# A new order of the work of a turn in the layers stage, on all engines

### Which function is being tuned?

```python
def attn_layer(x, Wqkv, qs, ksc, Wo):           # 16 heads of 64, window 32
    q, k, v = jnp.split(x @ Wqkv, 3, -1)
    ...
    q = l2norm(q) * qs
    k = l2norm(k) * ksc
    ...
    q = q * cos * scale + rotate_half(q) * sin * scale
    k = k * cos * inv + rotate_half(k) * sin * inv
    out = local_attention(q, k, v)              # scores, mask, softmax, weighing
    ...
    return out @ Wo

def ffn_layer(x, g, bln, W1, b1, W2, b2):
    mu = x.mean(-1, keepdims=True)
    var = ((x - mu) ** 2).mean(-1, keepdims=True)
    xn = (x - mu) / jnp.sqrt(var + 1e-05) * g + bln
    hg = xn @ W1 + b1
    a, gate = jnp.split(hg, 2, -1)
    return a * jax.nn.gelu(gate, approximate=False) @ W2 + b2
```

### What was edited?

Every engine's loop gets another order, and the turn's cut moves: layers run over turns 8 to 23 and no longer 7 to 22, with one more turn ahead of them. On TensorE the turn now begins with the key projection, the variance, output projection and second half of the hidden layer (`other`) of the turn before; then come key transposes, scores, value projection, transposes of p, and, at the end, the query transposes of tile i + 3. The waits that stand ahead of the scores move from the query transposes into the key transposes, and those ahead of the weighing move from the output projection into the query projection. The wait for `out_done` moves from `ln_spread` to `ln_variance`, and `output` waits for `centred` in place of `dev_done`. ScalarE and VectorE take the weighed values of tile i in turn i, and both rotations on VectorE are for tile i + 4. Work and data are the same.

```diff
--- before.py
+++ after.py
@@ -1051,8 +1051,8 @@
                     def _(sp):
                         pass
 
-                BEFORE = range(-4, 7)
-                TURNS = range(7, 23)
+                BEFORE = range(-4, 8)
+                TURNS = range(8, 24)
 
                 def tiles_to(final):
 
@@ -1092,7 +1092,7 @@
                             def next_weights(i):
                                 if final or turns is BEFORE:
                                     return
-                                if i == 7:
+                                if i == 8:
                                     sp.wait_ge(*done("tables_done", 6))
                                     load_scales(sp, L + 1)
                                 elif i == 11:
@@ -1144,6 +1144,8 @@
                                     pe.wait_ge(*done("k_read", t))
                                 u, o = t % TILES // QT, WIN + t % QT * P
                                 for x in range(2):
+                                    if x == 1 and a == 0:
+                                        weigh_may_start(t - 4)
                                     last = nc.tensor.matmul(ps[:, x, :], xa[:, u, o:o + P],
                                                             wqk[:, a * INNER + x * CH:a * INNER + (x + 1) * CH], start=True, stop=True)
                                 last.then_inc(N["qk"[a] + "_ready"], 1)
@@ -1162,14 +1164,16 @@
                                     last = nc.tensor.matmul(ps[:, x, :], xa[:, u, o:o + P], wv[:, x * CH:(x + 1) * CH], start=True, stop=True)
                                 last.then_inc(N["v_ready"], 1)
 
-                            def turn_over(what, src):
+                            def turn_over(what, src, waits):
                                 for x in range(8):
+                                    if x == 7 and waits:
+                                        waits[0](waits[1])
                                     last = nc.tensor.transpose(ps[:, 2 + x // 4, (x % 4) * P:(x % 4 + 1) * P],
                                                                src[:, x * P:(x + 1) * P], ident[:])
                                 last.then_inc(N[what + "_turned"], 1)
 
                             def scores_may_start(t):
-                                if t < 0:
+                                if not 0 <= t < tiles:
                                     return
                                 pe.wait_ge(*done("mask_placed", t + 1))
                                 pe.wait_ge(*done("q_placed", t + 1))
@@ -1184,8 +1188,6 @@
                                     pe.wait_ge(*done("k_placed", t))
                                 pe.wait_ge(*done("q_unit", t + 1))
                                 for x in range(8):
-                                    if x == 7:
-                                        scores_may_start(t - 1)
                                     last = nc.tensor.transpose(ps[:, 2 + x // 4, (x % 4) * P:(x % 4 + 1) * P],
                                                                qkn[:, 0, x * P:(x + 1) * P], ident[:])
                                 last.then_inc(N["q_turned"], 1)
@@ -1195,7 +1197,7 @@
                                     return
                                 pe.wait_ge(*done("q_placed", t + 1))
                                 pe.wait_ge(*done("k_unit", t + 1))
-                                turn_over("k", qkn[:, 1, :])
+                                turn_over("k", qkn[:, 1, :], (scores_may_start, t - 1))
 
                             def transpose_p(t):
                                 if not 0 <= t < tiles:
@@ -1205,13 +1207,13 @@
                                 else:
                                     pe.wait_ge(*done("p_placed", t))
                                 pe.wait_ge(*done("p_done", t + 1))
-                                turn_over("p", pn[:, :, :].rearrange("p h j -> p (h j)"))
+                                turn_over("p", pn[:, :, :].rearrange("p h j -> p (h j)"), ())
 
                             def score(t):
 
                                 if not 0 <= t < tiles:
                                     return
-                                if t + 1 >= tiles:
+                                if not 0 <= t + 1 < tiles:
                                     scores_may_start(t)
                                 for h in range(LH):
                                     e = 64 * (h % 2)
@@ -1238,7 +1240,7 @@
 
                                 if not 0 <= t < tiles:
                                     return
-                                if not 0 <= t - 2 < tiles:
+                                if not 0 <= t + 4 < tiles:
                                     weigh_may_start(t)
                                 for k in range(4):
                                     for w in range(4):
@@ -1263,8 +1265,6 @@
                                     pe.wait_ge(*done("o_read_a", 2 * n + 2))
                                     pe.wait_ge(*done("g_read", n))
                                 for g in range(4 * half, 4 * half + 4):
-                                    if g % 4 == 3:
-                                        weigh_may_start(i)
                                     last = nc.tensor.matmul(ps[:, 6, 0:2 * P], wo[:, g, :], ot[:, n % 2, g, :], start=g == 0, stop=g == LH // 2 - 1,
                                                             skip_group_check=True)
                                 if half == 1:
@@ -1285,6 +1285,7 @@
                                 if c is None:
                                     return
                                 pe.wait_ge(*done("squared", c + 1))
+                                pe.wait_ge(*done("out_done", c))
                                 for x in range(4):
                                     last = nc.tensor.matmul(ps[:, 7, x:x + 1], lns[:, x * P:(x + 1) * P], mean_w[:, 0:1], start=True, stop=True)
                                 last.then_inc(N["var_ready"], 1)
@@ -1294,7 +1295,6 @@
                                 if c is None:
                                     return
                                 pe.wait_ge(*done("diag_done", c + 1))
-                                pe.wait_ge(*done("out_done", c))
                                 nc.tensor.matmul(ps[:, 7, :], ones_w[:], lns[:], start=True, stop=True).then_inc(N["spread_ready"], 1)
 
                             def hidden(c, g, half, name):
@@ -1325,7 +1325,7 @@
                                 if c is None:
                                     return
                                 if not (final and c == 3):
-                                    pe.wait_ge(*done("dev_done", c + 2))
+                                    pe.wait_ge(*done("centred", c + 2))
                                 pe.wait_ge(IN["w2_in"], 48 * (L + first + c // 4 + 1))
                                 pe.wait_ge(*done("h_done", 3 * c + 3))
                                 for g, (h0, w) in enumerate(HCH):
@@ -1334,20 +1334,20 @@
 
                             for i in turns:
                                 project_qk(i + 3, 1)
+                                ln_variance(i - 1)
+                                project(i - 1)
+                                other(i - 1)
+                                transpose_k(i + 2)
+                                score(i + 1)
+                                project_v(i + 2)
+                                transpose_p(i)
                                 ln_mean(i)
                                 ln_spread(i)
-                                transpose_q(i + 2)
-                                score(i + 1)
-                                transpose_k(i + 2)
-                                project_v(i + 2)
+                                project_qk(i + 4, 0)
+                                weigh(i)
                                 gate(i)
-                                transpose_p(i)
-                                project_qk(i + 4, 0)
-                                project(i)
-                                ln_variance(i)
-                                weigh(i)
-                                other(i)
                                 output(i)
+                                transpose_q(i + 3)
 
                         for x in range(2):
                             last = nc.tensor.matmul(ps[:, 4 + x, :], identb[:], lmask[:, 0, :].unsqueeze(1).to_broadcast([P, 8, 2 * WIN]), start=True, stop=True)
@@ -1470,19 +1470,19 @@
                                     nc.scalar.activation(gl[0:w, g, :], ps[0:w, 7, :], ACT.Gelu, bias=b1[0:w, 1, g:g + 1]).then_inc(N["gelu_done"], 1)
 
                             for i in turns:
-                                take_weighed(i - 1)
                                 place_mask(i + 1)
-                                square_qk(i + 3, 1)
-                                place_q(i + 2)
-                                ln_square(i)
                                 place_k(i + 2)
```

(40 more changed lines are left out.)

### Where does the old version spend its time?

The page is one execution under the profiler, slowest core; times in us unless marked ns, Lnnn a source line. Parts: engine busy times, 40 slices in busy tenths (PEclk is TensorE's granted clock), DMA queues, the critical chain, the costliest instruction groups (busy, mean ns, idle before and its releaser), DMA issues. The chain is left out here.

```text
span 5249.7 us, 164537 instructions
## 1 busy us (share of the span) xinstructions
PE 4577.8 (87%) x71292; PEld 2647.3 (50%) x71292; DVE 3638.7 (69%) x5228; ACT 3233.7 (62%) x4275; POOL 2203.1 (42%) x1271
## 2 busy tenths in 40 slices
PE   6999999778889889998998599689889888888997
PEld 2433334345555555555555234355555555555554
DVE  4877777267777777777776286477777777777773
ACT  1766656356666676666666156366766666676663
POOL 1111100055555565555654110265555555555551
PEclk6999999799999999999999689799999999999998
DMA  3212110012222222222222220122222222222221
GB/s 76 43 39 41 35 21 3 32 50 60 73 63 70 67 71 62 66 70 61 71 65 54 42 44 2 46 66 71 63 64 67 61 72 65 70 65 69 66 62 33
DMA packets 199210, 291.83 MB, mean 56 GB/s; under 512 B 53252, under 2 KB 75008, under 8 KB 197888
## 3 DMA queue, kind: packets, MB, share of 16 engines
q1 hardware_dynamic: 196744, 277.86, 21.2%
q10 hardware_dynamic: 1728, 3.15, 0.4%
HBM read 65.11 MB, written 13.63 MB: 15 GB/s over the span
## 5 line engine op out<-in xcount | busy, mean ns | idle before, releaser
L1147 PE MATMUL ps<-l_wqk,l_xa 128*128 128x512 f32 x1536 | 813.5, 656 | 83.3 <-DVE l_rs L1565 46.1
L1522 POOL TENSOR_TENSOR l_pn<-l_pe,l_rl 128x1024 f32<-128x1024 f32 x192 | 365.3, 1903 | 912.7 <-DVE l_rl L1603 912.7
L691 DVE TENSOR_REDUCE a_pm<-ps 128x1 f32<-128x512 f32 (+3 forms) x912 | 567.0, 658 | 213.5 <-PE ps L585 210.1
L789 ACT ACTIVATE a_pt<-ps 128x512 f32<-128x512 f32 x864 | 482.5, 600 | 329.2 <-PE ps L591 323.6
L1383 ACT ACTIVATE ps<-l_lmask 128x1024 f32<-128x1024 bf16 x192 | 197.4, 1028 | 544.3 <-DVE l_ot L1612 544.3
L1302 PE MATMUL ps<-l_lnx,l_w 128*128 128x512 f32 (+1 forms) x576 | 338.9, 672 | 219.8 <-ACT l_gl L1470 206.9
L1601 DVE TENSOR_REDUCE l_lsum<-l_pe 128x16 f32<-128x1024 f32 x192 | 234.2, 1220 | 404.9 <-ACT l_pe L1429 404.9
L1147 PEld LDWEIGHTS ps<-l_wqk,l_xa 128*128 128x128 f32 x1536 | 300.4, 207 | 424.5 <-issue 335.5
L1513 POOL TENSOR_TENSOR l_qkn<-l_rc,l_rn 128x1024 f32<-128x1024 f32 x192 | 386.1, 2011 | 279.4 <-DVE l_rn L1583 279.4
L1565 DVE TENSOR_TENSOR l_rs<-ps,l_tab 128x512 f32<-128x512 f32 x768 | 490.9, 681 | 0.0
L1505 POOL TENSOR_TENSOR l_rc<-l_rc,l_rs 128x1024 f32<-128x1024 f32 x192 | 453.9, 2364 | 41.5 <-DVE l_rs L1565 41.5
(11 more groups left out here) (223 smaller groups left out, 9144.7 us busy)
## 6 DMA issues: line engine op xcount, KB each, us to landing
l_vw<-l_vrow SPq DMA_DIRECT2D x1152, 128.0 KB
l_vw<-l_vrow SPq DMA_DIRECT2D x768, 64.0 KB
l_wqk<-in_lWqkv SPq DMA_DIRECT2D x24, 512.0 KB, 4.0
scratch<-a_parts SPq DMA_DIRECT2D x12, 768.0 KB, 4.8
a_qs<-scratch SPq DMA_DIRECT2D x72, 128.0 KB
a_ks<-scratch SPq DMA_DIRECT2D x60, 128.0 KB
l_wv<-in_lWv SPq DMA_DIRECT2D x12, 512.0 KB, 3.3
l_wo<-in_lWo SPq DMA_DIRECT2D x12, 512.0 KB, 4.7
```

The source lines that it names most:

```text
L691: nc.vector.tensor_reduce(to, src, AX.X, ALU.max).then_inc(s1_free, 1)
L789: nc.scalar.activation(pt[:, K % 3, n - GROUPS[k][0], :], ps[:, 3 + N2 % 3, :], ACT.Exp).then_inc(s2_free, 1)
L1147: last = nc.tensor.matmul(ps[:, x, :], xa[:, u, o:o + P], wqk[:, a * INNER + x * CH:a * INNER + (x + 1) * CH], start=True, stop=True)
L1522: nc.gpsimd.tensor_tensor(pn[:, :, :], pe_[:, :, :], rl[:].unsqueeze(2).to_broadcast([P, LH, 2 * WIN]), ALU.mult).then_inc(N["p_done"], 1)
```

### What were the times without the change?

| | |
|---|---|
| median of 3 runs | 5244.99 us (5243.79 to 5270.32) |
| the profiled execution | 5251.49 us |
| its span | 5249.7 us |
| TensorE busy (matmul) | 4577.8 us, 87% |
| VectorE busy | 3638.7 us, 69% |
| ScalarE busy | 3233.7 us, 62% |
| GpSimd busy | 2203.1 us, 42% |
| mean granted TensorE clock | 0.933 |

### Did it help?

Faster: a run takes 4.9% less time than it did.

| | before | after |
|---|---|---|
| median | 5253.23 us of 4 runs (5243.79 to 5270.32) | 4997.0 us of 4 runs (4975.61 to 5014.16) |
| ratio | | 0.9507, 95% interval 0.9459 to 0.9554 |
| span of the profiled execution | 5249.7 us | 4990.8 us |
| mean granted TensorE clock | 0.933 | 0.938 |

The kernel became 256 us faster. First the page after, its busy times, and then TensorE's clock by slices.

The account below looks back on a forecast made before the run. The prediction took TensorE, busy about 90% of the layers stage, to set the pace. From 5245 us it took 240 us of vanished waits and added 90 of new waits and 15 of extra costs: 5110 us, range 4990 to 5250.

Parts of the forecast that it names:

- TensorE sets the pace in the layers stage: Layers stage: TensorE is busy about 90% of each 100 us, and a turn takes 18 to 19.5 us.
- The waits for the gelu and for the rotations vanish, about 240 us: TensorE's waits for the gelu, 206.9 us, and the projections' for rotations, 53.2 us, nearly vanish behind other work: about 240 us.
- New waits for q, mask and deviation, 90 us: Ahead of key transposes: 0.4 us in many turns, 1.5 us in one of four; at most 150 us, 90 counted.
- The extra turns and the held moves of values, 15 us: One more turn ending each call, and value moves held behind the output weights' load, cost some 15 us.
- Only the idle tenth can be won: TensorE, layers stage: nothing is added or removed, so only its idle tenth can be won.
- The strongest rival, mask and q late by 2 us in every turn, 5350 us: Key transposes and scores wait about 1.8 us per turn over 192 turns, ending near 5350 us; slower overall had 0.15.

### Why was the prediction right, and where it was off?

The forecast was 5110 us, from 4990 to 5250; measured were 4997 us, 7 us inside the fast edge. The direction and the first mechanism were right, and the gain, 256 us, was nearly twice the 135 us of the forecast. That it lies in the range at all is in part luck: a cost that was counted too low (the held moves of values, below) hid part of a gain that was not counted.

In what follows gate and other are TensorE's two halves of the hidden layer in a turn; the gelu is applied to gate, and other waits for it, since both take the same bank.

**TensorE sets the pace in the layers stage.** Right: from the first to the last turn of a layers stage it was busy 89% of that stretch before (3161 of 3552 us, both calls together) and 93% after.

**The waits for the gelu and for the rotations vanish, about 240 us.** Right in the sum of the rows: 206.9 us for the gelu became 4.7, the value projection's 53.2 us became 1.1. The reason given was not enough. For the gelu the forecast had distance alone: more TensorE work between gate and other. With only `other` moved behind the next key projection, the kernel before took 5316 us, 1.2% more, because VectorE's copy of the weighed values stood behind the product, which waits for other; copy, mask and scores came late, and the matmuls waited 165.5 us for the mask. With the copy ahead of the product too it took 5153 us. The distance is needed all the same: with other put back into its own turn, the changed kernel took 5428 us (one run), and other waited 241 us.

**New waits for q, mask and deviation, 90 us.** About right in the sum: the matmuls of the key transposes wait 22.7 us for q and 54.8 us for the mask, 77.5 us in all, and the wait for the deviation is gone from the list. The mask's part is as forecast in kind, 51 waits of 1.1 us where 1.5 us were given to the one turn of four with the deviation's table load. The 0.4 us for q in many turns hardly reach the matmuls, which wait for it 18 times; the weight loads do so 144 times, 83.7 us. And 14.3 us of waiting for the mask stood already before, ahead of the query transposes.

**The extra turns and the held moves of values, 15 us.** Mis-sized. The span outside the stretch of the turns grew by 10 us; the turn that was added stands at the head of each call and not at its end. The held moves cost 62 us: with the load of the output weights issued one turn later the changed kernel took 4935 us. The queue of DMA issues waits in turn 17 for an output projection that the change moved into turn 18, and the moves of the values stand behind. This is part of the changed kernel's time, given back by it.

**Only the idle tenth can be won.** This is the step that failed. Of the 269 us that the layers stretch lost, 165 us were idle time, near what the terms above give, but 104 us were busy time of the same matmuls. Their clock accounts for about half. The record of the granted clock has 194.5 us at 1.2 GHz in that stretch before and 81.9 us after; the difference of 112.6 us holds 56 us of work at full speed. In the kernel before, the last idle time of over 0.6 us ahead of such a stretch is in 40 of 52 cases one of the hidden layer's matmuls, whose idle time, 219.8 us, is for the gelu in 206.9 us. One of these stretches, ahead of which the clock was 1.00 (us, PE, PEld, DVE, ACT, POOL, granted clock, DMA):

```profile
2022.00:2033.00 11.00, 9.21 (x155) 6.00 (x155) 8.50 (x13) 9.76 (x13) 4.82 (x3) 1.00 0.20 55
2033.00:2037.20 4.20, 4.20 (x6) 1.73 (x7) 2.59 (x4) 1.42 (x2) 4.20 (x3) 0.59 0.61 158
```

In the first line TensorE idles for 1.8 us in all; in the second TensorE is busy throughout, at 0.59. The Trainium skill, TensorE: Matmul & The Clock Gate, section A second HAM failure mode: psum-queue depth-cycling, tells of a bf16 kernel in which short idle times between groups of matmuls, where work cycles through PSUM banks, bring the clock down again and again. The trace agrees, with 52 such stretches before and 18 after, and no single idle time of TensorE over 2.5 us in the 3552 us before. The sum of idle time isn't the measure: with other alone moved there was more of it than before (468 against 390 us) and less of the low clock (157 us). Idle time in pieces of over 1 us goes with it better: 262 us before, 241 with other alone moved, 149 after and 122 with other late and the copy early, where the low clock has 194.5, 157, 81.9 and 58 us. That is a match of sums, and no run changed the clock alone. After, the wait behind the held moves is one such piece: 1702 to 1709 us, which holds the end of the 4.65 us wait, has a granted clock of 0.54, and with the held moves gone 44 us of low clock are left.

The other 48 us of busy time are not explained by the clock. Busy time less half the low-clock time is 3064 us before and 3016 us after. Three of the kernels with TensorE's old order but for other have 3065 to 3068 us, so the 48 us go mostly with TensorE's own order. They aren't fixed by it: with the exponentials late it is 3036 us, and in the changed kernel with other put back 3095 us. In the traces, with low-clock time counted half, most of it lies in the query transposes (199 us before, 166 after) and the output projection (350 and 324 us), while the projections of q and k need more (651 and 667 us). From the middle of the first two the change took the waits on semaphores, and put them into the key transposes and the query projection. That fits the projection and not the key transposes, which need no more than before (200 and 196 us); no run tried it alone.

**The strongest rival, mask and q late by 2 us in every turn, 5350 us.** It didn't come about in the changed kernel. Its parts are real: the kernel before with other late alone took 5316 us and waited 165.5 us for the mask. With other late, the copy early and ScalarE's exponentials late it took 5365 us, and waited 192 us for the gelu and 111 us for the scaled q.

**The main cause.** TensorE's idle time in the layers stage fell from 390 to 225 us, because the new order puts other TensorE work between each result and its use through the other engines; its busy time fell by 104 us, about half of it with the time at the low clock. No one part does it. In steps, each on top of the last, as a ratio to the kernel before measured beside it: other late, 1.012 (5316 us); the weighed copy early, 0.982 (5153 us); the order of the other engines (deviations early, exponentials late, normalising last), 0.968 (5093 us); TensorE's own order with the remaining moves on the other engines, 0.951 (4997 us), or 0.940 (4935 us) without the held moves. So the first two steps together give 1.8%, the third 1.4% and the last 1.7%, or 2.8% without the held moves. The last is the one with the most moves in it: value projection behind key transposes and scores, output projection and other behind the key projection, the layer norm's matmuls elsewhere, query transposes last. Which of these counts most is left open. What the traces show is its effect: the turn that ends the layer norm falls from 19.8 to 17.0 us, the waits of the mean for the product (81 us) and of the output for the deviation (48 us) vanish, and those of the projections for rotations go from 104 to 32 us.

### What carries over to other kernels?

Before a wait is moved away, follow the releasing instruction further: who stands behind it on its own engine, and which bank or buffer that one frees. Here the same move on TensorE made the kernel 1.2% slower or 1.8% faster, by the place of one 0.68 us copy on VectorE. When work moves across the cut of a turn, look also for waits on it in queues that carry other transfers, and count the clock: where idle time of TensorE was taken away here, busy time mostly came down with it.

### What was not expected of the hardware?

VectorE needed 52 us more for the same work. Two instructions of the layer norm grew by 81 us, and the others gave 29 us back; the two groups before (line engine op, xcount, busy us, mean ns, idle before):

```profile
L1651 DVE TENSOR_SCALAR l_lnx<-l_lnx,l_gcols 128x512 f32<-128x512 f32 x48 | 41.1, 856 | 2.6
L1639 DVE TENSOR_TENSOR l_lns<-ident,l_rdev 128x512 f32<-128x512 f32 x48 | 34.0, 707 | 1.6
```

and after:

```profile
L1639 DVE TENSOR_TENSOR l_lns<-ident,l_rdev 128x512 f32<-128x512 f32 x48 | 81.7, 1702 | 1.6
L1651 DVE TENSOR_SCALAR l_lnx<-l_lnx,l_gcols 128x512 f32<-128x512 f32 x48 | 74.4, 1551 | 4.4 <-DVE l_lnx L1647 2.3
...
L1647 DVE TENSOR_TENSOR l_lnx<-l_lnx,ps 128x512 f32<-128x512 f32 x48 | 30.5, 636 | 9.5 <-PE ps L1298 9.5
```

The two have inputs in SBUF alone, while L1647, with one in PSUM, got no slower. In the timeline after, the first overlaps a GpSimd instruction:

```profile
2001.04 2.36 POOL L1505 TENSOR_TENSOR lnc<-lnc,l_rs 128x1024 f32<-128x1024 f32 x1 [2.22 <-DVE l_rs L1565]
...
2002.20 1.74 DVE L1639 TENSOR_TENSOR l_lns<-ident,l_rdev 128x512 f32<-128x512 f32 x1
```

VectorE's instruction ends 0.54 us behind GpSimd's (2003.94 and 2003.40). The trace separates the two cases. Of the 48 executions of L1651 after, 44 begin inside a GpSimd instruction, take 0.90 to 1.74 us and end 0.28 us behind it; the other four take 0.545 us. Before, 36 begin so and 12 don't, with 0.96 and 0.546 us on average. For L1639 it is 46 of 48 after, with 1.75 us, and 2 of 48 before; the others take 0.69 us. The Trainium skill, SBUF — State Buffer, section SBUF: two separate sides, says that a VectorE instruction with two SBUF inputs, against a GpSimd one that reads SBUF, or one in a 2-port mode, shares a pair of ports with GpSimd's: whichever starts first has it for its whole length, and the other blocks. L1639 has two SBUF inputs and agrees. L1651 has one beside its columns of factors; the rows agree for it too if it runs in such a mode, which the trace doesn't tell. The waits of the matmuls after that name these two lines sum to 2.7 and 2.6 us, so it cost little here.
